# Token stage of an early-fusion block: two taps of a 3x3 window stacked on the contraction rows, Sigmoid gates, input in row pieces

## The diff under test

Each image of a pair gets a tile `x_taps[:, e]` of its own, whose lower 64 partitions hold the padded image and whose upper 64 hold it shifted by one pixel. The taps (i, 0) and (i, 1) of an image are so one contraction over 128 rows. `x_both` holds both images as before for the third tap (i, 2). A tile has 6 units in place of 9 taps: three units of two matmuls (one per image) and three of one matmul. A unit of the hidden and token products of the first kind has 64 output columns, at partitions 0 or 64 of PSUM; its gates have 64 contraction rows, at partitions 0 or 64. The number of matmuls, Sigmoids and gatings in a tile stays 9 of each. Gates are Sigmoid and a plain product. The hidden products of the next tile are issued among the gates of this one, with two `h1` buffers; the token products follow one unit later. The take-up of the previous tile's tokens stands at the start of a tile, ahead of its first gating. The padded input is loaded in 7 pieces of rows, 5 DMAs each, into the three copies; there is no copy into `x_pad`. Casts of a post-processed block move to the tile after that of its rotation.

```diff
+        x_both = sbuf("x_both", [P, PH, PW])
+        x_taps = sbuf("x_taps", [P, 2, PH, PW])
-        h1 = sbuf("h1", [P, CT])
+        h1 = sbuf("h1", [P, 2, CT])
+        def load_rows(eng, p, n, done):
+            r0, r1 = n * IMG_ROWS, (n + 1) * IMG_ROWS if n < CTILES - 1 else PH
+            a, b = r0 * PW, r1 * PW
+            eng.dma_start(x_both[:].rearrange("p h w -> p (h w)")[:, a:b], x[p][:, a:b]).then_inc(done, 16)
+            for e in range(2):
+                flat = x_taps[:, e].rearrange("p h w -> p (h w)")
+                for half in range(2):
+                    eng.dma_start(flat[C * half:C * (half + 1), a:b],
+                                  x[p][C * e:C * (e + 1), a + half:b + half]).then_inc(done, 16)
...
+        PE_AT = {1: [0], 2: [1], 4: [2], 5: [3]}
+        def gate_ops(u):
+            return [2 * u, 2 * u + 1] if u < KS else [KS + u]
...
     # SyncE, tile n of the loop over TAKEN
+                    load_rows(sp, p, CTILES - 1, last_rows)
...
+                        if 1 <= n < CTILES:
+                            sp.wait_ge(hidden_ready, n)
+                            sp.wait_ge(gated_ready, SHIFTS * n)
+                            load_rows(sp, after, n - 1, reload)
...
     # TensorE
+                        if u < KS:
+                            for e in range(2):
+                                last = nc.tensor.matmul(hidden_ps[C * e:C * (e + 1), 0:CT], w1p_sb[:, u],
+                                                        x_taps[:, e, r0 + u:r0 + u + IMG_ROWS, 0:W],
+                                                        start=(u == 0), stop=False, skip_group_check=True)
+                        else:
+                            i = u - KS
+                            last = nc.tensor.matmul(hidden_ps[:, 0:CT], w1b_sb[:, i],
+                                                    x_both[:, r0 + i:r0 + i + IMG_ROWS, 2:2 + W],
+                                                    start=False, stop=(u == UNITS_T - 1), skip_group_check=True)
...
+                        for s in gate_ops(u):
+                            g = n * SHIFTS + s
+                            if g >= 2:
+                                pe.wait_ge(sigmoid_ready, g - 1)
+                            if u < KS:
+                                e = s % 2
+                                nc.tensor.matmul(gate_ps[:, g % 2, 0:CT], w2p_sb[C * e:C * (e + 1), u],
+                                                 h1[C * e:C * (e + 1), n % 2], start=True, stop=True).then_inc(gate_ready, 1)
...
+                        for u in range(UNITS_T):
+                            gates(n, u)
+                            if n + 1 < CTILES:
+                                for h in ((0, 1), (2,), (3,), (4,), (5,), ())[u]:
+                                    hidden(n + 1, h)
+                            if u >= 1:
+                                out_tokens(n, u - 1)
+                            elif n >= 1:
+                                out_tokens(n - 1, UNITS_T - 1)
+                                value_products(pe, n)
...
+                                for stage in PE_AT.get(u, []):
+                                    product_stage(pe, due(n), stage)
...
     # ScalarE, tile n >= 1
+                        for u in range(UNITS_T):
+                            if u == UNITS_T - 1 and n + 1 < CTILES:
+                                relu(n + 1)
+                            for s in gate_ops(u):
+                                sigmoid(n, s)
...
+                                if u in (1, 2):
+                                    activation_stage(act, due(n), u - 1)
+                                if u in (1, 3):
+                                    activation_stage(act, due(n) - 1, 2 + u // 2)
+                    activation_stage(act, NPOST - 1, 2)
+                    activation_stage(act, NPOST - 1, 3)
...
     # VectorE, tile n >= 1
+                            if u == 0 and n >= 1:
+                                take_up(n)
+                                value_copies(dve, n)
+                            for s in gate_ops(u):
+                                gating(n, s)
...
+                                if u == 3:
+                                    vector_stage(dve, due(n), 1)
+                                if u in (4, 5):
+                                    vector_stage(dve, due(n), u - 2)
-                    nc.vector.tensor_copy(x_pad[:, 1:H + 1, 1:W + 1],
-                                          x_in[:].rearrange("p (h w) -> p h w", h=H)).then_inc(x_padded, 1)
```

More of the change, by code:

```diff
@@ L74, in tokens @@
 def tokens(nc, x, txt, conv_w, conv_b, proj_w, tables, h0_out, q_terms, k_terms, v_blocks):
-    w1, w2, w3 = conv_w
+    w1p, w1b, w2p, w2b, w3p, w3b = conv_w
     b1, b2, b3 = conv_b
@@ L146, in _ @@
             def _(sp):
-                load_pair(sp, 0, loaded)
-                pieces = [(w1_sb[:].rearrange("p s c -> p (s c)"), w1), (w2_sb[:].rearrange("p s c -> p (s c)"), w2),
-                          (w3_sb[:].rearrange("p s c -> p (s c)"), w3), (b1_sb[:], b1), (b2_sb[:], b2), (b3_sb[:], b3),
+                load_text(sp, 0, loaded)
+                for n in range(CTILES - 1):
+                    load_rows(sp, 0, n, loaded)
+                pieces = [(w1p_sb[:].rearrange("p s c -> p (s c)"), w1p), (w1b_sb[:].rearrange("p s c -> p (s c)"), w1b),
+                          (w2p_sb[:].rearrange("p s c -> p (s c)"), w2p), (w2b_sb[:].rearrange("p s c -> p (s c)"), w2b),
+                          (w3p_sb[:].rearrange("p s c -> p (s c)"), w3p), (w3b_sb[:].rearrange("p s c -> p (s c)"), w3b),
+                          (b1_sb[:], b1), (b2_sb[:], b2), (b3_sb[:], b3),
                           (wq_sb[:, 0], wq), (wq_sb[:, 1], wq_turned), (wk_sb[:, 0], wk), (wk_sb[:, 1], wk_turned),
@@ L386, in tokens @@
             before = (p + PAIRS - 1) & (PAIRS - 1)
+            after = (p + 1) & (PAIRS - 1)
             with nc.Block(no_gpsimd_drain=True) as block:
@@ new lines, in gates @@
+                    def gates(n, u):
+                        if u == 0:
+                            pe.wait_ge(h1_ready, n + 1)
+                        for s in gate_ops(u):
[6 more added lines that the diff above has]
+                                                 h1[C * e:C * (e + 1), n % 2], start=True, stop=True).then_inc(gate_ready, 1)
+                            else:
+                                nc.tensor.matmul(gate_ps[:, g % 2, 0:CT], w2b_sb[:, u - KS], h1[:, n % 2],
+                                                 start=True, stop=True).then_inc(gate_ready, 1)
@@ new lines, in relu, with sigmoid @@
+                    def relu(n):
+                        act.wait_ge(hidden_ready, n + 1)
+                        if n >= 2:
+                            act.wait_ge(gate_ready, (n - 1) * SHIFTS)
+                        nc.scalar.activation(h1[:, n % 2], hidden_ps[:, 0:CT], ACT.Relu, bias=b1_sb[:]).then_inc(h1_ready, 1)
+                    def sigmoid(n, s):
+                        g = n * SHIFTS + s
+                        act.wait_ge(gate_ready, g + 1)
+                        if g >= GATE_RING:
+                            act.wait_ge(gated_ready, g - GATE_RING + 1)
+                        u = s // 2 if s < 2 * KS else s - KS
+                        nc.scalar.activation(gate[:, g % GATE_RING], gate_ps[:, g % 2, 0:CT], ACT.Sigmoid,
+                                             bias=b2_sb[:, u:u + 1]).then_inc(sigmoid_ready, 1)
@@ L1555, in program @@
     chosen = scratch("chosen_dram", (B, S))
-    tokens(nc, a["x"], a["txt"], (a["w1"], a["w2"], a["w3"]), (a["b1"], a["b2"], a["b3"]),
+    tokens(nc, a["x"], a["txt"], (a["w1p"], a["w1b"], a["w2p"], a["w2b"], a["w3p"], a["w3b"]),
+           (a["b1"], a["b2"], a["b3"]),
            (a["wq"], a["wq_turned"], a["wk"], a["wk_turned"], a["wv"]),
@@ L1604, in arranged @@
     return {
-        "x": i["x"].reshape(PAIRS, P, IMG),
+        "x": x_rows,
         "txt": i["txt"].reshape(PAIRS, 2, TXT, C),
-        "w1": by_shift(i["L0_tok_W1"].reshape(C, SHIFTS, C)),
-        "w2": by_shift(i["L0_tok_W2"].reshape(C, C, SHIFTS).transpose(0, 2, 1)),
-        "w3": by_shift(i["L0_tok_W3"].reshape(C, SHIFTS, C)),
+        "w1p": taps_in(w1), "w1b": third_tap(w1),
+        "w2p": taps_out(w2), "w2b": third_tap(w2),
+        "w3p": taps_in(w3), "w3b": third_tap(w3),
         "b1": both(i["L0_tok_b1"]),
-        "b2": both(i["L0_tok_b2"]),
+        "b2": np.ascontiguousarray(np.concatenate(
+            [np.concatenate([b2[:, 0::KS], b2[:, 1::KS]], 0), np.concatenate([b2[:, 2::KS]] * 2, 0)], 1)),
         "b3": both(i["L0_tok_b3"]),
```

237 lines of the change are left out of this document (115 added, 122 removed).

## The program it belongs to

```python
t = unfold3x3(x)                                   # [B, 3136, 64*9]
h1 = relu(einsum('bld,dc->blc', t, W1) + b1)       # 576 -> 64
s = sigmoid(einsum('blc,cd->bld', h1, W2) + b2)    # 64 -> 576
out = einsum('bld,dc->blc', t * s, W3) + b3        # 576 -> 64
h = concatenate([out, txt], axis=1)
h_norm = layernorm(h)                              # then q, k, v of attention
```

## Baseline

| | us |
|---|---|
| median of three runs | 5339.56 (5335.45 to 5346.69) |
| the profiled execution | 5347.1 |
| its span, first to last instruction | 5345.5 |
| token stage, four pairs | 219.6, 219.9, 220.0 and 220.0 |
| mean granted TensorE clock | 0.944 of 2.4 GHz |

### One profiled run, no edit

One profiled execution on the slowest core, in us unless ns is written; L12 is line 12 of the kernel. 1 busy time (PEld: TensorE's weight loads), 2 busy tenths in 40 slices (PEclk: granted clock), 3 DMA queues, 4 the chain that ended last, 5 costly groups with the idle time before them and its releaser, 6 DMA issues. The chain is left out here.

```text
span 5345.5 us, 109237 instructions
## 1 busy us (share of the span) xinstructions
PE 4621.0 (86%) x42956; PEld 1664.4 (31%) x42956; DVE 4160.2 (78%) x4691; ACT 3543.1 (66%) x7169; POOL 629.7 (12%) x1092
## 2 busy tenths in 40 slices
PE   8898986599999989999998999999899999965466
PEld 3443433133333233333332333333233333321122
DVE  5555555799989979998997999899799989964511
ACT  3344332188788878888887887887788788742133
POOL 2222222010010010001001000100110010012100
PEclk9999998599999989999998999999899999987688
DMA  3222122200010010001001000100100010024233
GB/s 108 67 67 71 57 66 73 62 12 8 6 36 10 6 32 12 8 6 37 8 6 34 10 8 6 38 8 6 34 10 8 6 38 8 6 66 140 67 104 100
DMA packets 168439, 194.27 MB, mean 36 GB/s; under 512 B 53452, under 2 KB 128380, under 8 KB 167036
## 3 DMA queue, kind: packets, MB, share of 16 engines
q1 hardware_dynamic: 167940, 187.49, 12.6%
HBM read 105.18 MB, written 81.36 MB: 35 GB/s over the span
## 5 line engine op out<-in xcount | busy, mean ns | idle before, releaser
L776 DVE TENSOR_REDUCE part_max<-max_scores 128x2 f32<-128x1024 f32 (+5 forms) x3208 | 3340.8, 1103 | 326.7 <-PE max_scores L740 229.5
L892 ACT ACTIVATE probs<-scores 128x512 f32<-128x512 f32 (+4 forms) x6272 | 3000.7, 538 | 610.6 <-PE scores L922 509.7
L946 PE MATMUL out_acc<-probs,v_keys 128*32 128x256 f32 (+2 forms) x23424 | 1788.0, 377 | 0.0
L740 PE MATMUL max_scores<-k_rows,q_rows 48*128 48x512 bf16 (+5 forms) x6416 | 1188.0, 370 | 216.5 <-DVE part_max L776 144.2
L922 PE MATMUL scores<-q_rows,k_rows 50*128 50x512 bf16 (+4 forms) x6272 | 1211.2, 354 | 88.2 <-ACT probs L892 44.0
L872 POOL TENSOR_SCALAR_AFFINE_SELECT probs<-probs 128x256 f32<-128x256 f32 (+1 forms) x832 | 336.1, 404 | 3485.6 <-ACT probs L892 3483.2
L740 PEld LDWEIGHTS max_scores<-k_rows,q_rows 48*128 48x128 bf16 (+1 forms) x6416 | 314.2, 94 | 1363.5 <-DVE part_max L776 860.5
L946 PEld LDWEIGHTS out_acc<-probs,v_keys 128*32 128x32 f32 x23424 | 462.8, 108 | 741.5 <-issue 621.3
L922 PEld LDWEIGHTS scores<-q_rows,k_rows 50*128 50x128 bf16 x6272 | 459.7, 94 | 424.6 <-ACT probs L892 237.7
L507 DVE SCALAR_TENSOR_TENSOR gated<-gate,x_pad 128x448 f32<-128x448 f32 x252 | 260.9, 1073 | 68.9 <-ACT gate L475 55.9
L446 PE MATMUL token_ps<-gated,w_sb 128*128 128x448 f32 x504 | 234.7, 556 | 33.0 <-DVE gated L507 33.0
(11 more groups left out here) (119 smaller groups left out, 1966.1 us busy)
## 6 DMA issues: line engine op xcount, KB each, us to landing
q_terms_dram<-q_st SPq DMA_DIRECT2D x174, 112.0 KB
q_rows<-q_terms_dram SPq DMA_DIRECT2D x180, 96.0 KB, 2.2
v_keys<-v_blocks_dram SPq DMA_DIRECT2D x18, 832.0 KB, 9.1
v_blocks_dram<-v_st SPq DMA_DIRECT2D x26, 512.0 KB, 3.4
k_rows<-k_terms_dram SPq DMA_DIRECT2D x36, 306.0 KB, 6.6
k_terms_dram<-k_st SPq DMA_DIRECT2D x174, 56.0 KB
x_in<-in_x SPq DMA_DIRECT2D x5, 1568.0 KB, 6.2
h_dram<-h SPq DMA_DIRECT2D x28, 224.0 KB, 2.0
```

What stands on the lines that cost most here:

```text
L740: last = nc.tensor.matmul(max_scores[0:m, n % M_RING, v, 0:keys], q_rows[rows, g, op[3], q0:q0 + m], k_rows[rows, (u // BU) % STEP_B, g, k ...
L776: nc.vector.tensor_reduce(part_max[0:m, u % 2, i, :, p, c], max_scores[0:m, n % M_RING, :, 0:keys], AX_X, ALU.max).then_inc(max_used, 1)
L892: nc.scalar.activation(probs[0:keys, k % P_RING, s, o:width[t]], scores[0:keys, (GH * k + s) % S_RING, o:width[t]], ACT.Exp, scale=float(H ...
L946: last = nc.tensor.matmul(out_acc[VW * s:VW * s + VW, lo:hi], v_keys[0:keys, u // BU, g, j, v * VW:(v + 1) * VW], probs[0:keys, k % P_RING ...
```

## Timing with the edit

| | before | after |
|---|---|---|
| median, us | 5342.29 (5335.45 to 5346.69, 4 runs) | 5285.49 (5279.56 to 5293.26, 4 runs) |
| profiled execution, its span | 5347.1, 5345.5 | 5293.26, 5291.7 |
| text transposes, the start of each pair | 17.7, 237.3, 458.0, 677.6 | 29.9, 234.0, 435.5, 638.5 |
| pairs 1 to 3 | 219.6, 220.7, 219.6 | 204.1, 201.5, 203.0 |
| first store of attention's results | 1046.4 | 989.2 |

The account below looks back on a forecast made before the run. TensorE's work was taken to bound the tile. 5347.1 less 98.4 (24.6 for each of four pairs) plus 12 at the start gave 5261, as a median 5255 us; own range 5225 to 5285, whole range 5215 to 5325.

Parts of the forecast that it names:

- Packing: TensorE runs both matmuls of a half-array pair at once: 0.75 us, not 1.5; nine matmuls 4.5, not 6.75 us.
- rival (b): Only the gates' row halves don't pack: 1.1 us a tile, 31 in all, 5285 us; chance 0.08.
- 0.1 us a change of halves: TensorE's price for switching between full array, column halves and row halves: 12 a tile, 1.3 us.
- The chain of a steady tile: The walk over ScalarE, VectorE and TensorE through the norm to the q products: 23.0 us a tile, TensorE waiting 3.7.
- Table loads: On ScalarE they stay at two a tile; two more, 2.6 us, if Relu needed its own.
- the product's form: VectorE's gatings: a plain product in place of (gate+1) times x was costed at nothing.
- the hidden x copy: End of a pair: the x_pad copy, 1.8 us, was hidden behind SyncE's stores; its removal gives nothing.
- rival (d): GpSimd meets gatings 0, 1 and 6 on the path: up to 73 us, 5292 to 5328; chance 0.10.
- The clock: TensorE's clock was taken to stay at 1.00 inside tiles despite a wait of 2 to 3 us before q.
- rival (c): The wait before q lets TensorE's clock fall: 2.2 us a tile, 63 in all, 5318 us; chance 0.10.
- The ends of the pairs: From tile 6's start through SyncE's last store issues to the next pair: 40.4 us, some 15 of it uncovered.
- The start: Program start: 32 more DMAs at 0.47 us, +15; scaling and copy go, -2.6; +12 us once.

Follow-up runs that it names:

- experiment 1: Changed kernel with every half matmul zero-padded to the full array, so that no pair packs; 5377.85 us, ratio 1.0066 to the kernel before.
- experiment 2: Changed kernel with only the gate pairs zero-padded to the full array, hidden and token pairs still halved; 5310.87 us, 0.9937 of the kernel before.
- experiment 4: Changed kernel with the reciprocal and normed ahead of gating 6 and the q products ahead of token unit 3; 5229.17 us, 0.9793 of the kernel before.
- experiment 3: Changed kernel with two extra, unused fp32 matmuls in TensorE's wait before the q products; 5260.11 us, 0.9849 of the kernel before.
- experiment 5: Changed kernel with the plain product written as (gate x 1) x image, the two-operation form; 5282.74 us, 0.9891 of the kernel before.
- experiment 7: Changed kernel with 3 of a pair's 12 last stores, k's mid and low parts, issued from ScalarE's queue; 5281.41 us, 0.9880 of the kernel before.
- experiment 6: Changed kernel with the first pair's 30 row-piece DMAs issued from ScalarE's queue, cos and sin last in SyncE's; 5299.41 us, 0.9917 of the kernel before.
- experiment 9: Changed kernel with the first pair's row pieces, and cos and sin behind them, issued from ScalarE's queue; 5285.82 us, 0.9896 of the kernel before.
- experiment 10: Changed kernel with the edits of experiment 4, experiment 7 and experiment 9 together; 5223.65 us, 0.9778 of the kernel before.

## Afterwards

### Why the prediction was right, and where its size was off

- **Packing.** Right, both kinds (experiments 1 and 2). A pair of passes costs what one does. The measured 5285 is also the price that rival (b) had; experiment 2 shows that it isn't (b).
- **0.1 us a change of halves.** Too low: in the timeline of after two gate halves follow each other to the next kind in 0.95 (322.22 to 323.17), which is 0.75 and 0.20; from column halves to full width it is 0.91 to 0.92. The Trainium skill (TensorEngine Tiling (Array Packing), Key Properties) says that a change of the tiling mode drains TensorE, without a price; the 0.27 that the prediction made of it from a row was no worse a guide than my 0.1. TensorE is busy for 20.8 us of the tile where the sum had 19.3, and its idle time is 2.2 where I had 3.7. The tile is 23.00 all the same, since q waits for normed and not for TensorE.
- **The chain of a steady tile.** Right, each station to 0.1 us; confirmed by moving it (experiment 4). Table loads and the product's form: right, and the hidden x copy too: from SyncE's last issue to the next pair it is 4.8 us with and without it. GpSimd doesn't meet the gatings on the path: rival (d) is out.
- **The clock.** This is the step that was mis-sized. I gave the fall in the wait before q a chance of 0.10, all or nothing, 2.2 us a tile. It happened in 11 of 24 tiles, 20 us in all, and again in the text tile, which I had not walked for it: 26.8 us by experiment 3 where the sum had nothing and rival (c) 63. Pairs of 201.5 to 204.1 in place of 195.3 are this term and little else. The Trainium skill (TensorE: Matmul & The Clock Gate, What's actually happening) has the rule that an idle stretch puts the clock back to half. The traces agree in part: the same 2.06 us did it in 6 of 16 tiles. What decides between them stays open: kernels with these waits unchanged had 9 (experiment 5), 14 (7) and 17 falls (6 and 9).
- **The ends of the pairs.** 42.1 from tile 6's first gate to the next transpose, where the sum had 40.4, with a clock fall inside; in experiment 3, without the fall, it is 40.7. That SyncE's issues are last is confirmed by experiment 7.
- **The start.** +12.2 for +12, but by luck: two errors of 3 us cancel. The last issue ahead of the transpose ends at 27.8 where before it ended at 9.9, +17.9 for the +15 of the sum; from there to the transpose it is 2.1 us where it was 7.8, 5.7 less for the 2.6 less of the sum. And the reason was half right: one queue's issues set the start in after, but spreading them wins 2.9 us only (experiment 9).
- **The total.** 5261 was forecast for the profiled execution, 5293.3 measured: 26.8 the clock, 2.2 the rest of the pairs, 0.2 the start, 3.4 later stages.

### What to carry to other kernels

When a change takes work from the engine that bounds a stage, walk the chain that it leaves bare and ask what TensorE does in the new wait: here 2 us of silence in front of q cost another 1.7 us in 11 of 24 tiles. Filling such a wait with work for nothing gave back 25 us; reordering so that the wait goes and the chain is shorter gave 56. A reciprocal that needs only Sqrt should not stand behind a table load and a gating in program order. Small transfers spread over more queues start earlier but need not land earlier: look at the share of the transfer engines first. And compare medians with care where the clock falls in some tiles and not in others: the same waits were followed by 9 to 17 falls, a spread of some 14 us that no edit aims at.

### What the runs showed of the hardware

- Matmuls of 64 contraction rows pack in pairs in fp32 as 64-column ones do: four records in 1.02 us against 1.77.
- After the same wait of 2.06 us the q products ran at full clock (1.77 us) or at about half (2.98 to 3.27); after waits of 0.26 to 1.00 us, 44 of them in experiments 3 and 4, and after 20 of 1.59 us in experiment 1, none ran at half clock. Nor is the wait all that counts: after 20 waits of 1.99 or 2.00 us in experiment 2 the clock fell twice, after 4 of 1.99 us in experiment 6 three times. The waits of 2.17 in the last tile of a pair fell 4 times of 4 in experiment 4 and once of 4 in experiment 10.
- The start's row pieces kept the transfer engines at a share of 1.12 for only 257 GB/s, where with cos and sin among them a share of 1.09 moved 300.
